# Expert tiles of a gated Flamingo block: rows loaded as they are and turned on TensorE, in place of transposing loads and separate loads of ids

## The chip, the cores and the metric

The kernel runs on one core of a Trainium2 chip. The metric is the device time in microseconds (us) of one execution; what is given is the median over the runs. Everything shown of the profile is from one profiled execution.

## The reference, cut to what matters

Two gated layers act on x of 32 sequences x 128 tokens x 128 channels, with a context of 32 x 77 x 128. Each layer is a cross-attention and a feed-forward, both added to x with a tanh gate. The last feed-forward is a mixture of 8 experts, of which each token uses its best two:

```python
gate_out = jnp.einsum('bsd,ed->bse', x, Wg)
top_v, top_i = jax.lax.top_k(gate_out, K)           # K = 2 of E = 8
probs = jax.nn.softmax(top_v, axis=-1)
for e in range(E):
    w_e = jnp.sum(probs * (top_i == e), axis=-1)
    h1 = jnp.einsum('bsd,hd->bsh', x, W1[e])        # D = 128 channels, H = 256
    h2 = jnp.einsum('bsd,hd->bsh', x, W2[e])
    y = jnp.einsum('bsh,dh->bsd', h1 * jax.nn.sigmoid(h1) * h2, W3[e])
    out = out + y * w_e[..., None]
```

## The kernel before

The program goes through a setup, the attention and feed-forward of layer 0, and `second_half`: the attention of layer 1 (`attention1`) and then the experts (`experts`). Each of the five engines runs its own list of instructions in order; semaphores are what orders one engine after another.

During the attention, GpSimd writes every finished token twice, once for each of its two experts, to a table in device memory, `w.tokens` (L1322, an indirect store). A row of the table has ROW = 272 fp16 numbers: the 128 channels as a high part, 128 as a low part (together they hold the number more exactly than fp16), and in the next two an int32 id, the row of `w.outputs` to which the result belongs. Rows of one expert lie together; the remaining rows hold an id out of bounds, which the last store skips.

The experts work on TILES = 39 tiles of T = 256 rows, all of one expert each. The row at which a tile begins and its expert come from a small table that VectorE computes last in the attention; SyncE and TensorE read one number of it per tile into a register (`value_load`). For tile n:

- SyncE (queue SP) issues a transposing load of the 256 rows (L1859) into `xt`, channels on partitions, a ring of RX = 4, and then a plain load of the ids (L1862) into `ids`, a ring of RI = 8. The load of ids n first waits until the scatter of tile n - 8 has landed, because its place in the ring is then free. Both loads are in one queue.
- TensorE, `rise(n)` (L1881): 12 matmuls with 256 columns make h1 and h2 in two PSUM banks, three of each in rotation. `fall(n - 3)` (L1893), LAG = 3 tiles later: 12 matmuls with 128 columns make y.
- ScalarE: `squash(n)` (L1912) the tanh of h1; `copy_out(n - 4)` (L1924) y to `y_rows`, a ring of RY = 6; `hidden_high(n - 1)` (L1918). In this order in each turn of its loop.
- VectorE: `hidden_low(n - 2)` (L1955), `halve(n)` (L1944), `hide(n)` (L1950).
- GpSimd: `send(n)` (L1984), two indirect stores of 128 rows each to `w.outputs`, at the ids. They count up `y_out`.

When all scatters have landed, SyncE loads `w.outputs` back in 8 pieces (L1870), VectorE adds them to x with their shares (L1962), and ScalarE's queue stores the result.

In the profile most buffers of this stage carry the name `layer_kv`: they are cut out of the memory that held the keys of the attention.

Of the kernel before, what the change touches and what calls it, by code (L numbers as in the profile page):

```python
# [5 lines left out]
FP16 = mybir.dt.float16  # L6
INT32 = mybir.dt.int32
UINT32 = mybir.dt.uint32
UINT8 = mybir.dt.uint8
ALU = mybir.AluOpType  # L10
ACT = mybir.ActivationFunctionType
AX = mybir.AxisListType

B, S, D = 32, 128, 128
C = 77
H = 16
# [8 lines left out]
T = 256  # L25
ROW = 2 * 128 + 16
TILES = (2 * B * S + E * (T - 1)) // T
# [8 lines left out]
WS = 64.0  # L36
# [1781 lines left out]

def experts(m, a, w, bank, keys):
    LAG = 3  # L1820
    RX, RI, RY, RB = len(w.x_in), len(w.id_in), len(w.y_out), len(w.both_in)
    RH, RW = 3, 6
    ids = m.sb("ids", [S, RI, T // S, 2], FP16)
    at = [0]

    def within_keys(count, length, dt=FP32):

        size = count * length * (1 if dt == FP16 else 2)
        view = keys[:, at[0]:at[0] + size]
        at[0] += size  # L1830
        return (view if dt == FP16 else view.bitcast(FP32)).rearrange("p (n k) -> p n k", n=count)

    xt = within_keys(RX, 2 * T, FP16).rearrange("p n (i s) -> p n i s", i=2)
    tanh, half, hidden = (within_keys(n, MH * T).rearrange("p n (j s) -> p n j s", j=MH) for n in (2, 2, RH))
    hidden_h, hidden_l = (within_keys(RW, MH * T, FP16).rearrange("p n (j s) -> p n j s", j=MH) for _ in range(2))
    y_rows = within_keys(RY, T // S * D).rearrange("p n (r d) -> p n r d", d=D)
    both = w.ctx[:].rearrange("p (n c i) d -> p n c i d", n=RB, i=2)
    (h_done, tanhed, halved, hid_in, hid_hi, hid_lo, y_done, y_copied, summed, finished) = (
        m.sem(n) for n in ("h_done", "tanhed", "halved", "hid_in", "hid_hi", "hid_lo", "y_done", "y_copied", "summed",
                           "finished"))  # L1840
    x_in, id_in, y_out, both_in, stored = w.x_in, w.id_in, w.y_out, w.both_in, w.stored
    h1 = [bank[i][:, :].rearrange("p (j s) -> p j s", s=T) for i in range(3)]
    h2 = [bank[3 + i][:, :].rearrange("p (j s) -> p j s", s=T) for i in range(3)]
    y = [bank[6 + i][:, 0:T // S * D].rearrange("p (r d) -> p r d", d=D) for i in range(2)]
    SENDS = 16 * (T // S)

# [4 lines left out]
    def sync(sp):  # L1851
        sp.wait_ge(w.tabled, 2)
        for sent in w.sent:
            sp.wait_ge(sent, 16 * B)
        for n in range(TILES):
            row = sp.value_load(w.table[0:1, 0, n:n + 1], min_val=0, max_val=ROWS - T)
            if n >= RX:
                sp.wait_ge(h_done, n - RX + 1)
            sp.dma_start_transpose(xt[:, n % RX], w.tokens[bass.ds(row, T), 0:2 * D]).then_inc(x_in[n % RX], 16)  # L1859
            if n >= RI:  # L1860
                sp.wait_ge(y_out[(n - RI) % RY], SENDS * ((n - RI) // RY + 1))
            sp.dma_start(ids[:, n % RI], w.tokens[bass.ds(row, T), 2 * D:2 * D + 2].rearrange("(r p) c -> p r c", p=S),  # L1862
                         ).then_inc(id_in[n % RI], 16)
        for i in range(RY):
            sp.wait_ge(y_out[i], SENDS * used(RY, i, TILES))
        back = w.outputs.rearrange("(b s i) d -> s b i d", s=S, i=2)
        for k in range(NCH):
            if k >= RB:
                sp.wait_ge(finished, k - RB + 1)
            sp.dma_start(both[:, k % RB], back[:, CH * k:CH * k + CH]).then_inc(both_in[k % RB], 16)  # L1870

    def tensor(pe):
        def rise(n, first):
            pe.wait_ge(x_in[n % RX], 16 * (n // RX + 1))
            if n >= 3:
                pe.wait_ge(hid_in, n - 2)
            for dst, i in ((h1[n % 3], 0), (h2[n % 3], 1)):
                for j in range(MH):
                    wh, wl = (x[:, i, bass.ds(first + j, 1), :].rearrange("p o h -> p (o h)") for x in (w.moeh, w.moel))
                    for k, (wt, x) in enumerate(((wh, 0), (wl, 0), (wh, 1))):  # L1880
                        last = pe.matmul(dst[:, j], wt, xt[:, n % RX, x], start=k == 0, stop=k == 2)  # L1881
            last.then_inc(h_done, 1)

        def fall(n, first):
            pe.wait_ge(hid_lo, n + 1)
            if n >= 2:
                pe.wait_ge(y_copied, n - 1)
            for r in range(T // S):
                rows = slice(S * r, S * r + S)
                for j in range(MH):  # L1890
                    wh, wl = (x[:, bass.ds(first + j, 1), :].rearrange("p o d -> p (o d)") for x in (w.w3h, w.w3l))
                    for k, (x, wt) in enumerate(((hidden_h, wh), (hidden_h, wl), (hidden_l, wh))):
                        last = pe.matmul(y[n % 2][:, r], x[:, n % RW, j, rows], wt, start=j == 0 and k == 0,  # L1893
                                         stop=j == MH - 1 and k == 2)
            last.then_inc(y_done, 1)

        def expert(n):
            return pe.value_load(w.table[0:1, 1, n:n + 1], min_val=0, max_val=MH * (E - 1))

        pe.wait_ge(w.tabled, 2)  # L1900
        for n in range(TILES + LAG):
            if n < TILES:
                rise(n, expert(n))
            if n >= LAG:
                fall(n - LAG, expert(n - LAG))

    def scalar(act):
        def squash(n):
            act.wait_ge(h_done, n + 1)
            if n >= 2:  # L1910
                act.wait_ge(halved, n - 1)
            act.activation(tanh[:, n % 2], h1[n % 3], ACT.Tanh, scale=0.5 / WS).then_inc(tanhed, 1)  # L1912

        def hidden_high(n):
            act.wait_ge(hid_in, n + 1)
            if n >= RW:
                act.wait_ge(y_done, n - RW + 1)
            act.activation(hidden_h[:, n % RW], hidden[:, n % RH], ACT.Copy).then_inc(hid_hi, 1)  # L1918

        def copy_out(n):  # L1920
            act.wait_ge(y_done, n + 1)
            if n >= RY:
                act.wait_ge(y_out[n % RY], SENDS * (n // RY))
            act.activation(y_rows[:, n % RY], y[n % 2], ACT.Copy, scale=w.moe_out[:]).then_inc(y_copied, 1)  # L1924

        for n in range(TILES + LAG + 1):
            if n < TILES:
                squash(n)
            if n >= LAG + 1:
                copy_out(n - LAG - 1)  # L1930
            if 1 <= n < TILES + 1:
                hidden_high(n - 1)
        for k in range(NCH):
            rows = slice(CH * k, CH * k + CH)
            act.wait_ge(finished, k + 1)
            act.dma_start(a["out"].rearrange("b s d -> s b d")[:, rows], w.X[:, rows]).then_inc(stored, 16)
        act.wait_ge(stored, 16 * NCH)

    def vector(dve):
        def halve(n):  # L1940
            dve.wait_ge(tanhed, n + 1)
            if n >= 2:
                dve.wait_ge(hid_in, n - 1)
            dve.scalar_tensor_tensor(half[:, n % 2], tanh[:, n % 2], 1.0, h1[n % 3], ALU.add, ALU.mult).then_inc(halved, 1)  # L1944

        def hide(n):
            dve.wait_ge(halved, n + 1)
            if n >= RH:
                dve.wait_ge(hid_lo, n - RH + 1)
            dve.scalar_tensor_tensor(hidden[:, n % RH], half[:, n % 2], 1.0 / (WS * WS), h2[n % 3], ALU.mult,  # L1950
                                     ALU.mult).then_inc(hid_in, 1)

        def hidden_low(n):
# [25 lines left out]
    def gpsimd(pool):  # L1979
        def send(n):  # L1980
            pool.wait_ge(y_copied, n + 1)
            pool.wait_ge(id_in[n % RI], 16 * (n // RI + 1))
            for r in range(T // S):
                pool.indirect_dma_start(w.outputs, bass.IndirectOffsetOnAxis(ap=ids[:, n % RI, r].bitcast(UINT32), axis=0),  # L1984
                                        y_rows[:, n % RY, r], None, bounds_check=2 * B * S - 1,
                                        oob_is_err=False).then_inc(y_out[n % RY], 16)

        for n in range(TILES):
            send(n)
# [36 lines left out]
def flamingo(nc, a):  # L2026

    with ExitStack() as stack:
# [3 lines left out]
        w = Weights()  # L2032
# [32 lines left out]
        def sems(name, count):  # L2065
            return [stack.enter_context(nc.semaphore(f"{name}{i}")) for i in range(count)]

        w.cleared, w.stored, w.tabled, w.shared = (sems(name, 1)[0] for name in ("cleared", "stored", "tabled", "shared"))
        w.sent, w.doubled, w.x_in, w.id_in, w.y_out, w.both_in = (
            sems(name, count) for name, count in (("sent", 2), ("doubled", 2), ("x_in", 4), ("id_in", 8), ("y_out", 6), ("both_in", 4)))  # L2070

        with ExitStack() as ctx_stack:
            w.ctx = ctx_stack.enter_context(nc.sbuf_tensor("ctx", [S, B, D], FP32))
# [55 lines left out]
```

## Time and profile before

| | us |
|---|---|
| median of 3 runs (lowest, highest) | 1317.5 (1317.34, 1319.68) |
| the profiled execution, its own time | 1318.74 |
| its span, from first to last instruction | 1316.9 |
| first load of the experts issued | 1155.43 |
| first `rise` starts | 1158.31 |
| last `rise` starts | 1275.25 |
| last scatter issued | 1290.38 |

Times in views count from the start of the span. PE is TensorE's matmuls, PEld its weight loads, DVE VectorE, ACT ScalarE, POOL GpSimd, SPq SyncE's queue of DMA issues. "layer_kv L1912" is the instruction of line 1912 that writes layer_kv. "issue" is idle time for which the profile shows no wait.

### The profile page before, as it was taken

Reading aid. Unit: us, or ns where it says so; the run is one execution under the profiler, and the core shown is the slowest. Engines: PE = TensorE matmul, PEld = TensorE weight load, DVE = VectorE, ACT = ScalarE, POOL = GpSimd, SP = SyncE. Lnnn points to the kernel's source line nnn. Section 1 sums busy time; section 2 is a strip of 40 time slices with the busy share of each in tenths; the row PEclk is TensorE's granted clock in tenths of the full one; section 3 lists DMA queues with packets and bytes.
Section 4 is the critical chain, followed back from the end, with each engine's and each line's share of the span. In section 5 each row is a group of like instructions: output and inputs, shape, how many; then the busy total and the mean of one; then the engine's idle time right before and its main releaser. Section 6 shows DMA issues by size and latency. Waiting matters only on the chain.

```text
span 1316.9 us, 36339 instructions
## 1 busy us (share of the span) xinstructions
PE 1024.1 (78%) x13317; PEld 805.0 (61%) x13317; DVE 875.7 (66%) x2471; ACT 857.1 (65%) x1791; POOL 891.0 (68%) x1065
## 2 busy tenths in 40 slices
PE   0569899985886459999999999989999992067770
PEld 0445677772554248888787777868777782046650
DVE  5789788885886866666666666656666661146655
ACT  0559899882664548888787877868777782034440
POOL 1170799992676727667688888898888897626661
PEclk9959555556998579999999999999999995589995
DMA  9995000000122001111212113131121212133336
GB/s 218 253 284 120 8 17 15 16 17 4 41 41 49 1 0 34 31 30 30 46 34 50 35 36 56 30 63 26 41 48 34 55 34 49 46 62 83 81 69 192
DMA packets 210049, 78.38 MB, mean 60 GB/s; under 512 B 149663, under 2 KB 206154, under 8 KB 209883
## 3 DMA queue, kind: packets, MB, share of 16 engines
q1 hardware_dynamic: 190075, 61.96, 22.3%
q0 software_dynamic: 4544, 8.67, 2.4%
q10 hardware_dynamic: 15264, 5.51, 1.7%
q8 instruction: 108, 1.77, 0.5%
q14 instruction: 58, 0.48, 0.1%
HBM read 14.15 MB, written 30.47 MB: 34 GB/s over the span
## 4 chain that ended last, share of the span: by engine, by line
PE 38%; POOL 9%; issue 5%; DVE 4%; SPq 3%; DMA 2%; ACT 2%; POOLq 0%; DVEq 0%; ACTq 0%
PE bank L1402 9%; PE bank L1448 5%; PE bank L1881 4%; PE bank L1434 3%; PE bank L1430 3%; PE bank L1431 3%; PE bank L1432 3%; PE bank L1472 3%; PE bank L1419 2%; PE bank L1893 2%; SPq L1382 2%; POOL tokens L1322 2%; POOL attention_pl_c L1223 2%; POOL attention_pl_l L1223 2%; DVE X L1962 1%
## 5 line engine op out<-in xcount | busy, mean ns | idle before, releaser
L1665 DVE TENSOR_REDUCE attention_negmax<-bank 128x2 f16<-128x410 f32 x256 | 137.8, 579 | 164.6 <-PE bank L1419 164.6
L1223 POOL TENSOR_TENSOR attention_pl_l<-attention_probs_l,attention_ph_l 128x512 f16<-128x512 f32 x128 | 148.3, 1158 | 96.5 <-ACT attention_ph_l L1547 94.7
L636 POOL TENSOR_TENSOR attention_probs_l<-attention_probs,attention_probs_h 77x512 f16<-77x512 f32 x128 | 145.3, 1152 | 52.8 <-ACT attention_probs_h L718 48.6
L1223 POOL TENSOR_TENSOR attention_pl_c<-attention_probs_c,attention_ph_c 77x512 f16<-77x512 f32 x128 | 147.7, 1154 | 0.0
L1984 POOL DMA_INDIRECT outputs<-layer_kv,experts_ids x78 | 78.9, 1011 | 59.4 <-ACT layer_kv L1924 42.8
L1402 PE MATMUL bank<-layer_kv,ah 128*128 128x128 f16 x1024 | 108.6, 220 | 11.9 <-PEq L2097 11.8
L1434 PEld LDWEIGHTS bank<-identh,attention_negmax 128*128 128x128 f16 (+1 forms) x1024 | 83.3, 107 | 55.8 <-issue 0.2
L1448 PE MATMUL bank<-attention_vh_l,attention_ph_l 128*128 128x65 f16 x512 | 96.0, 195 | 17.9 <-POOL attention_pl_c L1223 17.9
L1659 DVE SCALAR_TENSOR_TENSOR attention_tl<-bank,attention_th 128x512 f16<-128x512 f32 x128 | 87.9, 687 | 29.4 <-ACT attention_th L1538 29.4
L1402 PE MATMUL bank<-v1h,layer_kv 128*128 128x256 f16 (+1 forms) x512 | 106.3, 275 | 1.4 <-DVE attention_vl_c L1672 1.3
L1547 ACT ACTIVATE attention_probs_l<-bank 128x512 f32<-128x512 f32 x128 | 76.2, 595 | 38.2 <-PE bank L1434 36.4
L1434 PE MATMUL bank<-identh,attention_negmax 128*128 128x128 f16 (+1 forms) x1024 | 98.9, 219 | 0.0
L1430 PE MATMUL bank<-attention_th,layer_kv 128*128 128x512 f16 (+1 forms) x256 | 97.2, 380 | 1.2 <-issue 1.0
L1431 PE MATMUL bank<-attention_th,layer_kv 128*128 128x512 f16 (+1 forms) x256 | 97.1, 379 | 0.0
L1432 PE MATMUL bank<-attention_tl,layer_kv 128*128 128x512 f16 (+1 forms) x256 | 97.0, 379 | 0.0
L1448 PE MATMUL bank<-attention_vh_c,attention_ph_c 77*128 77x65 f16 x512 | 96.1, 196 | 0.0
L1448 PE MATMUL bank<-attention_vl_l,attention_ph_l 128*128 128x65 f16 x512 | 96.0, 193 | 0.0
L1448 PE MATMUL bank<-attention_vh_c,attention_pl_c 77*128 77x65 f16 x512 | 95.9, 193 | 0.0
L1448 PE MATMUL bank<-attention_vh_l,attention_pl_l 128*128 128x65 f16 x512 | 95.8, 193 | 0.0
L1448 PE MATMUL bank<-attention_vl_c,attention_ph_c 77*128 77x65 f16 x512 | 95.8, 192 | 0.0
L1402 PE MATMUL bank<-layer_kv,al 128*128 128x128 f16 x512 | 94.0, 220 | 0.0
L1402 PEld LDWEIGHTS bank<-layer_kv,ah 128*128 128x128 f16 x1024 | 84.4, 98 | 12.7 <-issue 12.2
(365 smaller groups left out, 4024.3 us busy)
## 6 DMA issues: line engine op xcount, KB each, us to landing
tokens<-blank SPq DMA_DIRECT2D x1, 18360.0 KB, 71.0
ctx<-outputs SPq DMA_DIRECT2D x8, 512.0 KB, 5.3
X<-in_x SPq DMA_DIRECT2D x4, 512.0 KB, 9.7
attention_pay<-attention_pay SPq DMA_DIRECT2D x8, 256.0 KB, 2.7
out<-X ACTq DMA_DIRECT2D x8, 256.0 KB, 4.9
attention_turned_h<-attention_heads_h SPq DMA_TRANSPOSE x96, 2.2
attention_turned_l<-attention_heads_l SPq DMA_TRANSPOSE x96, 2.4
outputs<-layer_kv,experts_ids POOLq DMA_INDIRECT x78
```

The lines of the kernel that those rows point to most:

```text
L636: pool.tensor_tensor(probs_l[:, n % SLOTS], probs[:, n % 2], probs_h[:, n % SLOTS], ALU.subtract).then_inc(p_split, 1)
L1223: last = pool.tensor_tensor(low[:, g % 2], whole[:, g % 2], high[:, g % 2], ALU.subtract)
L1402: last = pe.matmul(dst, x, y, start=i == 0, stop=i == 2)
L1430: pe.matmul(dst, kh, th[:, g], start=True, stop=False)
L1431: pe.matmul(dst, kl, th[:, g], start=False, stop=False)
L1432: pe.matmul(dst, kh, tl[:, g], start=False, stop=False)
L1434: last = pe.matmul(dst[:, h], negmax[:, g, h:h + 1].broadcast_to([S, width]), w.identh[:], start=False, stop=h == HG - 1)
L1448: last = pe.matmul(mix[:, h], x, y, start=i == 0, stop=i == len(products) - 1)
L1547: last = act.activation(dst[:, g % 2], by_key_l, ACT.Exp)
L1659: dve.scalar_tensor_tensor(tl[:, g].rearrange("p h s -> p (h s)"), bank[0][:, :], 1.0 / AS, th[:, g].rearrange("p h s -> p (h s)"), ALU.mu ...
L1665: last = dve.tensor_reduce(negmax[:, g, 2 * i:2 * i + 2], score[i], AX.X, ALU.max, negate=True)
L1984: pool.indirect_dma_start(w.outputs, bass.IndirectOffsetOnAxis(ap=ids[:, n % RI, r].bitcast(UINT32), axis=0), y_rows[:, n % RY, r], None, ...
```

## The change

The transposing loads and the loads of ids are replaced by one plain load of whole rows per tile, 256 rows of 544 bytes, into `rows`, a ring of 8 tiles with tokens on partitions. The ids stay in it, and `send` takes them from there. A new function `turn(n)` on TensorE multiplies the four 128x128 blocks of a tile by the identity, which puts channels on partitions in one of two PSUM banks; a new function `channels(n)` on ScalarE copies that bank (512 columns) to `xt`, which now is a ring of 4 in the memory of `w.ah`, no longer used then. Both run two tiles ahead of `rise`. To free two banks, h1 and h2 have two banks each in place of three. The ring of `hidden_h` and `hidden_l` has 4 places in place of 6, and the separate `ids` buffer is gone.

```diff
@@ experts, sync @@
             row = sp.value_load(w.table[0:1, 0, n:n + 1], min_val=0, max_val=ROWS - T)
             if n >= RX:
-                sp.wait_ge(h_done, n - RX + 1)
-            sp.dma_start_transpose(xt[:, n % RX], w.tokens[bass.ds(row, T), 0:2 * D]).then_inc(x_in[n % RX], 16)
-            if n >= RI:
-                sp.wait_ge(y_out[(n - RI) % RY], SENDS * ((n - RI) // RY + 1))
-            sp.dma_start(ids[:, n % RI], w.tokens[bass.ds(row, T), 2 * D:2 * D + 2].rearrange("(r p) c -> p r c", p=S),
-                         ).then_inc(id_in[n % RI], 16)
+                sp.wait_ge(turned, n - RX + 1)
+                sp.wait_ge(y_out[(n - RX) % RY], SENDS * ((n - RX) // RY + 1))
+            sp.dma_start(rows[:, n % RX], w.tokens[bass.ds(row, T), :].rearrange("(r p) c -> p r c", p=S)).then_inc(rows_in[n % RX], 16)
@@ experts, tensor @@
+        def turn(n):
+            pe.wait_ge(rows_in[n % RX], 16 * (n // RX + 1))
+            if n >= 2:
+                pe.wait_ge(x_ready, n - 1)
+            for i in range(2):
+                for r in range(T // S):
+                    last = pe.matmul(by_channel[n % 2][:, i, S * r:S * r + S], rows[:, n % RX, r, D * i:D * i + D], w.identh[:],
+                                     start=True, stop=True)
+            last.then_inc(turned, 1)
+
         def rise(n, first):
-            pe.wait_ge(x_in[n % RX], 16 * (n // RX + 1))
-            if n >= 3:
-                pe.wait_ge(hid_in, n - 2)
+            pe.wait_ge(x_ready, n + 1)
+            if n >= 2:
+                pe.wait_ge(hid_in, n - 1)
...
         pe.wait_ge(w.tabled, 2)
+        for n in range(2):
+            turn(n)
         for n in range(TILES + LAG):
+            if n + 2 < TILES:
+                turn(n + 2)
             if n < TILES:
                 rise(n, expert(n))
@@ experts, scalar @@
+        def channels(n):
+            act.wait_ge(turned, n + 1)
+            if n >= RT:
+                act.wait_ge(h_done, n - RT + 1)
+            act.activation(xt[:, n % RT], by_channel[n % 2], ACT.Copy).then_inc(x_ready, 1)
...
+        for n in range(2):
+            channels(n)
         for n in range(TILES + LAG + 1):
+            if n + 2 < TILES:
+                channels(n + 2)
             if n < TILES:
                 squash(n)
@@ experts, gpsimd, send @@
-            pool.wait_ge(id_in[n % RI], 16 * (n // RI + 1))
+            pool.wait_ge(rows_in[n % RX], 16 * (n // RX + 1))
```

## Rows read from the trace of the kernel before

**Rows 1.** Busy time by windows: window, us, PE PEld DVE ACT POOL, PEclk, DMA, GB/s.
```profile
1195.00:1205.00 10.00, 8.01 (x81) 6.18 (x79) 6.61 (x11) 4.44 (x9) 6.82 (x7) 1.00 0.40 85
```

**Rows 2.** Chain that ended last, its pieces in the stage: start us, us, what.
```profile
1155.43 1.24 SPq L1859
...
1269.07 1.48 PE bank L1881 x12
...
1275.25 1.50 PE bank L1881 x12
...
1290.38 2.13 DMA outputs<-layer_kv,experts_ids
1292.62 3.54 DMA ctx<-outputs
```

**Rows 3.** Waits of the stage: us in total, times, longest us.
```profile
PE bank L1881 <- DMA layer_kv<-tokens: 17.7, 4, 15.8
```

**Rows 4.** Timeline of all engines, mid-stage: scatter 9 and the load of ids 17.
```profile
1203.03 0.98 POOL L1984 DMA_INDIRECT outputs<-layer_kv,experts_ids  x1 [0.30 <-issue]
...
1205.84 0.40 SPq L1862 DMA_DIRECT2D experts_ids<-tokens  x1
```

**Rows 5.** The same timeline, from rise(18) to the load of ids 22.
```profile
1213.36 0.28 PE L1881 MATMUL bank<-layer_kv,moeh 128*128 128x256 f16 x1 [0.50 <-issue]
...
1214.88 0.60 ACT L1912 ACTIVATE layer_kv<-bank 128x512 f32<-128x512 f32 x1 [1.77 <-PE bank L1881]
...
1215.11 0.23 PE L1893 MATMUL bank<-w3h,layer_kv 128*128 x1 [0.27 <-issue]
...
1215.37 0.47 ACT L1924 ACTIVATE layer_kv<-bank,moe_out 128x256 f32<-128x256 f32 x1
...
1215.86 0.22 PE L1893 MATMUL bank<-w3h,layer_kv 128*128 x1
...
1216.23 0.69 DVE L1950 SCALAR_TENSOR_TENSOR layer_kv<-layer_kv,bank 128x512 f32<-128x512 f32 x1
...
1216.39 0.28 PE L1881 MATMUL bank<-layer_kv,moeh 128*128 128x256 f16 x1 [0.31 <-issue]
...
1216.61 0.98 POOL L1984 DMA_INDIRECT outputs<-layer_kv,experts_ids  x1 [0.84 <-ACT layer_kv L1924]
...
1217.89 0.98 POOL L1984 DMA_INDIRECT outputs<-layer_kv,experts_ids  x1 [0.30 <-issue]
...
1220.32 0.39 SPq L1862 DMA_DIRECT2D experts_ids<-tokens  x1
```

**Rows 6.** The same timeline at the start of the stage, tiles 0 and 1.
```profile
1156.87 0.42 SPq L1862 DMA_DIRECT2D experts_ids<-tokens  x1
1158.04 1.24 SPq L1859 DMA_TRANSPOSE layer_kv<-tokens  x1
...
1158.31 0.39 PE L1881 MATMUL bank<-layer_kv,moeh 128*128 128x256 f16 x1 [15.81 <-DMA layer_kv<-tokens]
...
1161.08 0.60 ACT L1912 ACTIVATE layer_kv<-bank 128x512 f32<-128x512 f32 x1 [22.45 <-PE bank L1881]
...
1169.78 0.28 PE L1881 MATMUL bank<-layer_kv,moeh 128*128 128x256 f16 x1 [0.30 <-issue]
...
1173.06 0.99 POOL L1984 DMA_INDIRECT outputs<-layer_kv,experts_ids  x1 [19.97 <-ACT layer_kv L1924]
```

**Rows 7.** DMA issues of the stage: KB each, median us from issue to landing.
```profile
experts_ids<-tokens SPq DMA_DIRECT2D x39, 1.0 KB, 1.9
attention_pay<-attention_pay SPq DMA_DIRECT2D x2, 256.0 KB, 2.6
```

**Rows 8.** Instructions of the stage grouped by line and shape.
```profile
L1918 ACT ACTIVATE layer_kv<-layer_kv 128x512 f16<-128x512 f32 x39 | 24.5, 629 | 0.2 <-DVE layer_kv L1950 0.2
```

**Rows 9.** Windows of half a microsecond, TensorE alone: window, us, PE, clock, DMA, GB/s.
```profile
1281.50:1282.00 0.50, 0.43 (x8) 1.00 0.40 131
...
1284.50:1285.00 0.50, 0.00 (x0) 0.83 0.00 0
```

More of the change, by code:

```diff
@@ L1820, in experts @@
     LAG = 3
-    RX, RI, RY, RB = len(w.x_in), len(w.id_in), len(w.y_out), len(w.both_in)
-    RH, RW = 3, 6
-    ids = m.sb("ids", [S, RI, T // S, 2], FP16)
+    RX, RY, RB = len(w.rows_in), len(w.y_out), len(w.both_in)
+    RH, RW = 3, 4
     at = [0]
@@ L1831, in within_keys @@
         return (view if dt == FP16 else view.bitcast(FP32)).rearrange("p (n k) -> p n k", n=count)
-    xt = within_keys(RX, 2 * T, FP16).rearrange("p n (i s) -> p n i s", i=2)
+    rows = within_keys(RX, T // S * ROW, FP16).rearrange("p n (r c) -> p n r c", c=ROW)
+    xt = w.ah[:].rearrange("p (n i r) d -> p n i (r d)", i=2, r=T // S)
+    RT = H * D // (2 * T)
     tanh, half, hidden = (within_keys(n, MH * T).rearrange("p n (j s) -> p n j s", j=MH) for n in (2, 2, RH))
@@ L1837, in experts @@
     both = w.ctx[:].rearrange("p (n c i) d -> p n c i d", n=RB, i=2)
-    (h_done, tanhed, halved, hid_in, hid_hi, hid_lo, y_done, y_copied, summed, finished) = (
-        m.sem(n) for n in ("h_done", "tanhed", "halved", "hid_in", "hid_hi", "hid_lo", "y_done", "y_copied", "summed",
+    (turned, x_ready, h_done, tanhed, halved, hid_in, hid_hi, hid_lo, y_done, y_copied, summed, finished) = (
+        m.sem(n) for n in ("turned", "x_ready", "h_done", "tanhed", "halved", "hid_in", "hid_hi", "hid_lo", "y_done", "y_copied", "summed",
                            "finished"))
-    x_in, id_in, y_out, both_in, stored = w.x_in, w.id_in, w.y_out, w.both_in, w.stored
-    h1 = [bank[i][:, :].rearrange("p (j s) -> p j s", s=T) for i in range(3)]
-    h2 = [bank[3 + i][:, :].rearrange("p (j s) -> p j s", s=T) for i in range(3)]
+    rows_in, y_out, both_in, stored = w.rows_in, w.y_out, w.both_in, w.stored
+    h1 = [bank[i][:, :].rearrange("p (j s) -> p j s", s=T) for i in range(2)]
+    h2 = [bank[2 + i][:, :].rearrange("p (j s) -> p j s", s=T) for i in range(2)]
+    by_channel = [bank[4 + i][:, :].rearrange("p (i s) -> p i s", s=T) for i in range(2)]
     y = [bank[6 + i][:, 0:T // S * D].rearrange("p (r d) -> p r d", d=D) for i in range(2)]
@@ L1872, in tensor @@
     def tensor(pe):
+        def turn(n):
[7 more added lines that the diff above has]
+            last.then_inc(turned, 1)
         def rise(n, first):
-            pe.wait_ge(x_in[n % RX], 16 * (n // RX + 1))
-            if n >= 3:
-                pe.wait_ge(hid_in, n - 2)
-            for dst, i in ((h1[n % 3], 0), (h2[n % 3], 1)):
+            pe.wait_ge(x_ready, n + 1)
+            if n >= 2:
+                pe.wait_ge(hid_in, n - 1)
+            for dst, i in ((h1[n % 2], 0), (h2[n % 2], 1)):
                 for j in range(MH):
@@ L1880, in rise @@
                     for k, (wt, x) in enumerate(((wh, 0), (wl, 0), (wh, 1))):
-                        last = pe.matmul(dst[:, j], wt, xt[:, n % RX, x], start=k == 0, stop=k == 2)
+                        last = pe.matmul(dst[:, j], wt, xt[:, n % RT, x], start=k == 0, stop=k == 2)
             last.then_inc(h_done, 1)
@@ L1911, in squash @@
                 act.wait_ge(halved, n - 1)
-            act.activation(tanh[:, n % 2], h1[n % 3], ACT.Tanh, scale=0.5 / WS).then_inc(tanhed, 1)
+            act.activation(tanh[:, n % 2], h1[n % 2], ACT.Tanh, scale=0.5 / WS).then_inc(tanhed, 1)
         def hidden_high(n):
@@ L1943, in halve @@
                 dve.wait_ge(hid_in, n - 1)
-            dve.scalar_tensor_tensor(half[:, n % 2], tanh[:, n % 2], 1.0, h1[n % 3], ALU.add, ALU.mult).then_inc(halved, 1)
+            dve.scalar_tensor_tensor(half[:, n % 2], tanh[:, n % 2], 1.0, h1[n % 2], ALU.add, ALU.mult).then_inc(halved, 1)
         def hide(n):
@@ L1949, in hide @@
                 dve.wait_ge(hid_lo, n - RH + 1)
-            dve.scalar_tensor_tensor(hidden[:, n % RH], half[:, n % 2], 1.0 / (WS * WS), h2[n % 3], ALU.mult,
+            dve.scalar_tensor_tensor(hidden[:, n % RH], half[:, n % 2], 1.0 / (WS * WS), h2[n % 2], ALU.mult,
                                      ALU.mult).then_inc(hid_in, 1)
@@ L1981, in send @@
             pool.wait_ge(y_copied, n + 1)
-            pool.wait_ge(id_in[n % RI], 16 * (n // RI + 1))
+            pool.wait_ge(rows_in[n % RX], 16 * (n // RX + 1))
             for r in range(T // S):
-                pool.indirect_dma_start(w.outputs, bass.IndirectOffsetOnAxis(ap=ids[:, n % RI, r].bitcast(UINT32), axis=0),
+                pool.indirect_dma_start(w.outputs, bass.IndirectOffsetOnAxis(ap=rows[:, n % RX, r, 2 * D:2 * D + 2].bitcast(UINT32), axis=0),
                                         y_rows[:, n % RY, r], None, bounds_check=2 * B * S - 1,
@@ L2068, in flamingo @@
         w.cleared, w.stored, w.tabled, w.shared = (sems(name, 1)[0] for name in ("cleared", "stored", "tabled", "shared"))
-        w.sent, w.doubled, w.x_in, w.id_in, w.y_out, w.both_in = (
-            sems(name, count) for name, count in (("sent", 2), ("doubled", 2), ("x_in", 4), ("id_in", 8), ("y_out", 6), ("both_in", 4)))
+        w.sent, w.doubled, w.rows_in, w.y_out, w.both_in = (
+            sems(name, count) for name, count in (("sent", 2), ("doubled", 2), ("rows_in", 8), ("y_out", 6), ("both_in", 4)))
         with ExitStack() as ctx_stack:
```

## Prediction

> **What bounds the kernel now.** I read the windows first. The change touches only the stage of the experts, and there TensorE is busy 8.0 of 10 us at the full granted clock, the other engines less [rows 1]. The chain of waits says the same: it runs through `rise` and `fall` from the first tile to the last, then through GpSimd's last scatters, the load of the results and VectorE's sum [rows 2]. One tile costs 3.09 us: rise(18) starts at 1213.36 and rise(38) at 1275.25, 61.89 us for 20 tiles [rows 2, 5]. Of it 1.5 us are `rise`, 1.0 `fall`, and twice about 0.3 us lie idle in front of them [rows 2, 5].
>
> Then the waits. TensorE waited 17.7 us for transposing loads, but 15.8 of these are the one wait for the first tile, behind the end of the attention [rows 3]. So the loads that the change removes cost the steady state next to nothing. They can give back at most the other 1.9 us.
>
> Last I followed one tile through the timeline, because the change moves a wait. Tile 14: squash(18) starts at 1214.88, copy_out(14) at 1215.37, its two scatter instructions at 1216.61 and 1217.89, and the load of ids 22, which waits for them to land, at 1220.32 [rows 5]. This load is wanted by send(22) only, far later, and the transposing load queued behind it is that of tile 23. The reader should see that the path has room today: it is not what TensorE waits for.
>
> **What the change removes and adds.** Per tile SyncE loses a transposing issue of 1.24 us; it had been beside TensorE's work [rows 2]. TensorE gets 4 matmuls with 128 columns. Twelve of that shape start over 0.75 us (1215.11 to 1215.86), 0.068 us each; after the last start 0.53 us pass until the next `rise` starts (1216.39) [rows 5]. So from the start of a `turn` to the start of the `rise` behind it I count 3 x 0.068 + 0.53 = 0.73 us, and to TensorE's own work a tile adds 4 x 0.068 = 0.27 us, up to 0.42 if the two semaphore waits in front show. ScalarE gets one copy of 512 columns; its copy of this size takes 0.63 us [rows 8]. It is released 0.43 us after the `turn` starts and is done by 1.2 us, before squash(n) can start at 0.73 + 1.52 = 2.25 us. It is hidden, and would cost its 0.63 us only if squash had to wait behind it.
>
> The gap ahead of `rise` deserves a look, as the 0.73 us rest on it. The row shows 0.31 us in which TensorE is idle after 12 matmuls, where the register is read [rows 5]. The Trainium skill, "TensorE: Matmul & The Clock Gate", table of specifications, gives the engine a queue 64 deep with a partial reorder window, so by that rule the matmuls of `turn` could run while the sequencer reads ahead, and a `turn` would cost 0.42 us; my sum would be 15 x 0.31 = 4.7 us lower. The row has 12 matmuls in that very place and still the gap, so I keep 0.73.
>
> Two banks in place of three for h1 and h2 cost nothing: hide(18) is over at 1216.92, 3.56 us after rise(18) began [rows 5], and rise(20) comes 6.2 us after it. With that cover gone rise(n + 2) would wait for hide. The same holds for `xt` (freed by rise(n - 4)) and for `hidden_h` with 4 places: tile n - 4 has gone through fall(n - 4) a loop turn before.
>
> **The wait that is moved.** Row load n now waits for the scatter of tile n - 8, as ids n did. But now TensorE needs it at turn(n), which stands before rise(n - 2), while scatter n - 8 hangs on squash(n - 4). Tile 22 at today's pace: rise(20) starts near 1219.6, so turn(22) would want its rows at 1218.8; the scatter of tile 14 frees the ring at 1220.32, and only then is the load issued [rows 5]. It comes some 4 us late. TensorE waits in its order, and rise(20), fall(17), squash(20), copy_out(16) and send(16) wait behind it, which is what row load 24 waits for. That closes a ring over two tiles, whose length sets the pace. From turn(m) to turn(m + 2):
>
> - start of `turn` to start of `rise`: 0.73 [rows 5]
> - `rise` to `squash`: 1214.88 - 1213.36 = 1.52 [rows 5]
> - `squash` to `copy_out`: 0.49; its 0.47; to the first scatter instruction 0.77; to the second 1.28 [rows 5]
> - second scatter instruction to the load it releases: 2.43 [rows 5]; bounds 2.24, from 1290.38 to 1292.62 at the end [rows 2], and 2.81, from 1203.03 to 1205.84 [rows 4]
> - load issued to landed: no row of 139 KB exists (256 x 544 bytes). The ids, 256 pieces but 1 KB, take 1.9, and the first load of results, 512 KB, 3.54 [rows 2, 7]. Between them by size: 1.9 + 1.64 x 139 / 512 = 2.35; a 256 KB copy with 2.6 fits [rows 7]. Bounds 1.9 and 3.54
> - landed to first matmul: the last scatter landed at 1290.38 + 2.13 = 1292.51 and what it released began 0.11 later [rows 2]. For TensorE I take 0.15, bounds 0 and 0.3.
>
> Sum 10.19 us for two tiles, 5.1 us for one. TensorE's own work for two tiles is 2 x 3.45 = 6.9, so it would stand idle 3.3 us in each ring turn. GpSimd needs 2 x 2.57 = 5.1 and isn't a limit.
>
> **The whole.** The first row load is issued at 1155.43 as now [rows 2]. Each next one follows 1.17 us later, the pace from an ids load to the next load (1156.87 to 1158.04) [rows 6]. turn(0) starts at 1157.9, turn(2), which stands ahead of rise(0), at 1160.3, rise(0) at 1161.1, 2.8 us later than before. From rise(0) to rise(4) was 11.5 us, from there to send(0) 3.3 us [rows 6]; four turns and four missing waits for transposing loads about balance, I take 12.0 + 3.3 + 0.2. send(0) at 1176.6, turn(8) at 1176.6 + 1.28 + 2.43 + 2.35 + 0.15 = 1182.8. Turns 8 to 38 are 15 ring turns of 10.19 = 152.9: turn(38) at 1335.7, rise(36) at 1336.4. Before it started at 1269.07 [rows 2]. What follows holds no more turns and goes as before: GpSimd's last scatters and the sum. So the span grows by 67.3 us to 1384.2, the execution from 1318.7 to 1386.0; the median lies 1.2 us under the profiled one, so 1385 us.
>
> Bounds: the load 15 x (-0.45 or +1.19), the scatter 15 x (-0.19 or +0.38), the last step 15 x 0.15 either way, `turn` 15 x -0.31: low end about 1369, high end about 1411 with all together. Taking the load's two ends as the main ones, the range of this case is 1371 to 1403.
>
> **Rivals.**
> - The ring decides, and TensorE's clock falls. The granted clock fell from full to half about 2.9 us after a last matmul (busy until 1281.9, fall near 1284.8) [rows 9], and I forecast 3.3 us of idling per ring turn, in one piece. At half clock rise(0) took 2.77 us to its squash (1158.31 to 1161.08) and not 1.52 [rows 6]; with `turn` 1.4 us more per ring turn, if every one starts at half: 15 x 1.4 = 21, 1406 us. Against it: the two tiles of a ring turn may drift apart, so that the idling splits in two pieces of 1.65. Chance 0.17.
> - The ring wait is met in time, TensorE sets the pace. This needs a ring under 6.9 us, 3.3 less than my sum; no row gives that. Then 39 tiles x 0.27 to 0.42 = 11 to 16, + 2.8 at the start, - 1.9 of waits: near 1331. Chance 0.06.
> - Faster: the turns run in the idle 0.31 us ahead of `rise` [rows 5] and fill it, so that a tile costs 0.31 - 0.27 = 0.04 us less than now, 1.6 over all; the waits of 1.9 go too [rows 3], and as TensorE begins earlier, its clock rises sooner and takes back the 2.8 of the start: 1317.5 - 3.5 = 1314. It decides only if the gap is wholly filled and the ring is under 2 x 3.09 = 6.2 us, 4.0 less than my sum. Chance 0.02, and 0.01 for a balance with no change.
>
> Another page bears on this. "DMA: Bandwidth & Descriptors" in the Trainium skill, rules for kernel authors, says to issue a load early and wait late, since its fixed time is then hidden; by its fit of 2.0 us + bytes / 436e3 the row load is estimated at 2.3 us. No row has this load.
>
> **Chances and range.** Ring at full clock 0.74, ring at half clock 0.17, TensorE's pace 0.06, faster 0.02, same 0.01. The first is the forecast: 1385 us. The range 1370 to 1406 holds it and most of the second. Within 0.2% (2.6 us) two medians of this kernel can't be told apart. Slower by more: 0.97.
>
> **What would show it.** After: `rise` starts alternate, about 3.5 and 6.7 us apart, from tile 6 on; TensorE waits for the row load, some 15 times about 3.3 us, and SyncE waits for scatters before nearly each load from tile 8. The row load lands in 2.35 us. The clock column stays 1.00; if it shows 0.5 to 0.9, the first rival holds. ScalarE's new copy never delays `squash`. Wrong would be: no wait for rows at TensorE, or row loads issued earlier than 2.2 us after the scatter's second instruction.

## The result and the profile after

The changed kernel takes 1404.1 us (median; lowest 1397.0) against 1317.8 us for the kernel before: a ratio of 1.065, 95% interval 1.0631 to 1.0669. The forecast was 1385 us in a range of 1370 to 1406. One of its nine runs took 2579.3 us; it is left out of the ratio, and nothing on record says why it was so slow. The profiled execution of the changed kernel took 1399.95 us, with a span of 1398.2.

First the waits of the stage of the experts, from the view of waits of the changed kernel (us in total, times, longest us), TensorE's and then SyncE's queue:

```profile
PE bank L1878 <- DMA layer_kv<-tokens: 78.3, 21, 15.3
```
```profile
SPq L1861 <- DMA outputs<-layer_kv: 146.4, 31, 14.3
```

TensorE's wait for loads was 17.7 us, 15.8 of them for the first tile [rows 3]. The first tile's wait is much the same, 15.3. The other 63.0 us, in 20 waits, compare with 1.9 before, and they stand in front of L1878, the matmuls of `turn`. SyncE waits for scatters ahead of 31 row loads, which are tiles 8 to 38.

Then the chain that ended last, one way around in the middle of the stage (start us, us, what), in the changed kernel:

```profile
1243.81 0.61 PE bank L1878 x4
...
1244.68 2.65 PE bank L1890 x12
...
1247.85 0.48 ACT layer_kv L1943
...
1249.09 0.33 POOL outputs L2007
...
1250.37 2.17 DMA outputs<-layer_kv
...
1252.75 2.39 DMA layer_kv<-tokens
1255.14 0.05 issue
1255.18 0.61 PE bank L1878 x4
```

Every step of the forecast's ring is there in its order: turn, rise, ScalarE's copy of an earlier tile's y, the two scatter instructions of GpSimd, their landing, the row load, the turn two tiles later. It took 11.37 us; the forecast had 10.19. The excess is in the second line: `rise` takes 2.65 us where it took 1.48 [rows 2]. The clock shows why. Windows of half a microsecond, TensorE alone (window, us, PE busy, granted clock, DMA, GB/s), same kernel:

```profile
1241.50:1242.00 0.50, 0.17 (x4) 1.00 0.00 0
1242.00:1242.50 0.50, 0.00 (x0) 1.00 0.00 0
...
1243.50:1244.00 0.50, 0.19 (x3) 0.67 0.40 131
1244.00:1244.50 0.50, 0.41 (x4) 0.50 0.00 0
...
1246.50:1247.00 0.50, 0.50 (x5) 0.50 0.07 15
1247.00:1247.50 0.50, 0.50 (x9) 0.91 0.82 233
```

TensorE's last matmul ended near 1241.7, the clock fell from 2.4 to 1.2 GHz near 1243.7, just as the rows landed, and came back near 1247.1, shortly before `rise` was over at 1247.33. Over 10 us of the stage (PE, PEld, DVE, ACT, POOL, clock, DMA, GB/s) that looks like this, to be held against [rows 1]:

```profile
1240.00:1250.00 10.00, 6.64 (x56) 4.76 (x54) 3.96 (x6) 4.04 (x8) 3.06 (x4) 0.83 0.17 49
```

Every engine is busy for a smaller share of the time than before, and none is near 10 of 10 us: none of them is the limit. The row load, which no row of before could price, lands in 2.2 us (the DMA issues of the changed kernel; KB each, median us to landing):

```profile
layer_kv<-tokens SPq DMA_DIRECT2D x39, 136.0 KB, 2.2
```

### The profile page after: what moved, and what is told of

Same layout as the page of the kernel before. It is cut to its first block, busy times and chain, and to the rows that moved or that the text cites. A ratio compares the mean times of both kernels' runs of the same rounds, so it can differ in the third digit from the quotient of the medians.

```text
span 1398.2 us, 36719 instructions
## 1 busy us (share of the span) xinstructions
PE 1057.3 (76%) x13473; PEld 832.9 (60%) x13473; DVE 875.2 (63%) x2471; ACT 879.4 (63%) x1830; POOL 890.3 (64%) x1065
## 4 chain that ended last, share of the span: by engine, by line
PE 35%; POOL 9%; DMA 7%; issue 6%; DVE 4%; ACT 2%; SPq 2%; POOLq 0%; ACTq 0%; DVEq 0%
PE bank L1402 9%; PE bank L1448 5%; PE bank L1890 4%; PE bank L1434 3%; PE bank L1430 3%; PE bank L1431 3%; PE bank L1432 3%; PE bank L1472 3%; DMA outputs<-layer_kv 3%; DMA layer_kv<-tokens 3%; PE bank L1419 2%; POOL tokens L1322 2%; POOL attention_pl_c L1223 2%; SPq L1382 2%; POOL attention_pl_l L1223 1%
## 5 line engine op out<-in xcount | busy, mean ns | idle before, releaser
L2007 POOL DMA_INDIRECT outputs<-layer_kv x78 | 78.8, 1011 | 140.2 <-ACT layer_kv L1943 122.4
L1967 DVE SCALAR_TENSOR_TENSOR layer_kv<-layer_kv,bank 128x512 f32<-128x512 f32 x39 | 26.8, 687 | 135.4 <-ACT layer_kv L1931 135.3
```

## The experiments

The theory is the forecast's: row load n waits for the scatter of tile n - 8, and this wait closes a way around that spans two tiles. The rivals are that the engines' added work or the two PSUM banks set the pace, and, for the excess over the forecast, that the way around has another long step than the clock. Times are medians; ratios are to the kernel before, run beside them on the same chip.

### One place more, one place less

```diff
-("rows_in", 8)
+("rows_in", 9)      # ring9; ring7 has 7
```

> The changed kernel with 9 places in place of 8 in the ring of row loads; nothing else differs. Theory A, the ring of waits: row load n now waits for the scatter of tile n - 9, so that the way from a turn around to a turn spans three tiles in place of two. It takes 10.2 us at full clock, and TensorE's own work for three tiles is about 3 x 3.4 = 10.2, so TensorE sets the pace: 3.4 to 3.6 us a tile, 1328 to 1345 us in all, TensorE hardly waits for row loads, its clock stays near 1.00. Rival B, what was added or squeezed on the engines sets the pace (two banks in place of three for h1 and h2, ScalarE's copy, the turns): one place more changes nothing, 1404 us.

> The changed kernel with 7 places in the ring of row loads. Theory A: the way around spans one tile only, so each tile costs the whole 10.2 us at full clock or 11.4 with the clock fallen in each idle stretch. Turn 7 at about 1182, turn 38 31 x 11.4 = 353 us later, 1585 us in all (1550 at full clock). Rival B: no change, 1404 us.

With 9 places 1342.7 us, ratio 1.0177 (1.0157 to 1.0196). With 7 places 1586.9 us in its one run. One place more, room for one tile of 256 rows, saves 61 us; one place less costs 183. With 7 places the chain repeats once per tile (chain of waits, 7 places):

```profile
1204.80 0.61 PE bank L1878 x4
...
1216.05 0.61 PE bank L1878 x4
...
1227.49 0.61 PE bank L1878 x4
...
1398.53 0.61 PE bank L1878 x4
```

From 1204.80 to 1398.53 are 17 tiles, 11.40 us each. The way around has the same length as in the changed kernel, only now a single tile has to pay it. The engines have the same work in both kernels, so their work can't account for it. In one point the expectation missed: with 9 places TensorE still waits, 28.6 us in 14 waits, 15.4 of them for the first tile. Its tiles cost 3.78 us (start of squash 10 to squash 30, over 20), above TensorE's own pace: with three tiles to a way around the two lie so close together that a late landing shows. The clock fell too, once (one `rise` in the chain took 2.68 us, and the windows from 1240 to 1280 show 0.83 and 0.91). Here is a late landing, from the chain with 9 places:

```profile
1220.57 3.93 DMA outputs<-layer_kv
1224.70 2.16 DMA layer_kv<-tokens
```

### The same by the lead of the turns

```diff
-            if n + 2 < TILES:
-                turn(n + 2)
+            if n + 1 < TILES:
+                turn(n + 1)
```

and the same for `channels` on ScalarE; the ring stays at 8.

> The changed kernel with its ring of 8, but turn and the ScalarE copy run one tile ahead of rise in place of two. Theory A: turn(m) is then followed by rise(m - 1) and copy_out(m - 5), which frees the place of row load m + 3: three tiles on the way around as with 9 places, 3.4 to 3.6 us a tile and 1328 to 1345 us. Rival B: the engines have the same work and less lead to hide it, 1404 us or more.

1340.0 us, ratio 1.0155 (1.0135 to 1.0176). It is the time of 9 places without a place more. What costs is not the size of the ring but the distance between the tile whose scatter frees a place and the tile whose turn needs it.

### The clock

```diff
+            if n >= 8:
+                for _ in range(WARM):          # 16; warm24 has 24
+                    pe.matmul(by_channel[n % 2][:, 0, 0:S], w.identh[:], w.identh[:], start=True, stop=True)
             pe.wait_ge(rows_in[n % RX], 16 * (n // RX + 1))
```

The wait for `x_ready`, which stood behind the wait for the rows, now stands ahead of the added matmuls, since they write the same bank.

> The changed kernel, and ahead of each wait for a row load from tile 8 on TensorE makes 16 matmuls of the identity with itself, 128 columns, into the bank that the turn then overwrites. They are work that computes nothing; the output stays what it was. They take 1.1 us of an idle stretch, two per way around 2.2 of 3.3. Theory A with the clock as the whole of the miss: the granted clock stays at or near 1.00, the way around shrinks from 11.3 us to 10.2, 1385 to 1390 us although TensorE has more to do. Rival C, the way around is longer than forecast for another reason (the scatter or the load lands later, a queue): the clock may rise, the time stays at 1404 or grows.

1393.9 us, ratio 1.0581 (1.0553 to 1.0608): TensorE has 496 matmuls more to do, and the kernel is 10 us faster. Its chain in a part where the clock stayed at 1.00:

```profile
1246.85 0.40 PE bank L1881 x4
...
1247.76 1.50 PE bank L1893 x12
...
1252.30 2.26 DMA outputs<-layer_kv
...
1254.76 2.27 DMA layer_kv<-tokens
1257.03 0.05 issue
1257.08 0.40 PE bank L1881 x4
```

`rise` is back at 1.50 us and the way around is 10.23 us, the forecast's 10.19. But windows of 20 us show the clock at 0.83 to 0.91 in five of eight, so only part of the gain came. Hence a second run with more.

> As the kernel with 16 added matmuls ahead of each turn, but 24 of them, about 1.5 us at full clock, so that two of them nearly fill the idle 3.3 us of a way around. With 16 the way around was 10.2 us where the clock stayed at 1.00, but in part of the stage the clock still fell, and the time came down by only 10 us. Theory A with the clock: now it stays at 1.00 through the stage and the time is 1385 to 1390 us. If the added work itself already sets the pace, the way around is over 10.5 us at full clock and the time 1392 or more.

1393.8 us, ratio 1.058 (1.0563 to 1.0598): no better, and the expectation of 1385 to 1390 missed. The clock is better but not at 1.00 throughout: windows of 20 us show 1.00 in five of eight and 0.91 in three. The first ways around are 10.1 us (1191.26 to 1201.39, to 1211.50), as theory A has it. Later ones are up to 11.7, of these only two with a slower `rise`. Most of the others have a late landing in them, of a scatter or of a row load (chain of waits, 24 matmuls):

```profile
1247.85 3.39 DMA outputs<-layer_kv
1251.44 2.38 DMA layer_kv<-tokens
...
1282.49 3.83 DMA outputs<-layer_kv
```

A scatter that mostly lands in 2.26 us took 3.39 and 3.83, and row loads took up to 3.12 against a median of 2.2. In the chain of the changed kernel the scatters of this stretch took 2.17 to 2.71. Over the 15 ways around of this run (1180.04 to 1343.33) I add up some 8 us of longer landings and 2.6 us of slower `rise`; together they exceed 15 times 10.13 by 11.3 us. So the added matmuls take away most of the clock's share, and it comes back as later landings.

The traces show what the late landings have in common: the engines' own instructions are loaded by DMA as well. Below are the queues while the late scatter of 1282.49 was under way (1282.49 to 1286.32), and while the punctual one of 1294.82 was (to 1297.08); packets, MB, share of the 16 DMA engines:

```profile
q0 software_dynamic: 64, 0.13, 10.9%
q8 instruction: 1, 0.02, 2.2%
```
```profile
q0 software_dynamic: 64, 0.13, 17.9%
```

The instruction transfer, one piece of 16384 bytes, ran from 1283.87 to 1285.24, and the scatter's last piece of 4096 bytes started at 1285.22. With 9 places a scatter that took 4.53 us shows the same: instruction piece 1287.10 to 1288.59, a piece of the scatter at 1288.57. The chains of the changed kernel and of six of the runs (7 and 9 places, shorter lead, 16 and 24 matmuls, ids apart) hold 213 landings of scatters and row loads. Of these 154 had no instruction transfer beside them, and took 2.06 to 2.62 us; 59 had one, and 32 of them took more than 2.7, up to 4.53. More matmuls are also more instructions to load: from 1170 to 1350 us queue 8 carried 10 instruction transfers in the changed kernel, 14 with 16 added matmuls and 16 with 24. That the instruction transfer is what delays the landing is read from these times; no run varied the instructions alone.

### Ids loaded by themselves again

```diff
             if n >= RX:
                 sp.wait_ge(turned, n - RX + 1)
-                sp.wait_ge(y_out[(n - RX) % RY], SENDS * ((n - RX) // RY + 1))
-            sp.dma_start(rows[:, n % RX], ...).then_inc(rows_in[n % RX], 16)
+            sp.dma_start(rows[:, n % RX, :, 0:2 * D], ...).then_inc(rows_in[n % RX], 16)
+            if n >= RI:
+                sp.wait_ge(y_out[(n - RI) % RY], SENDS * ((n - RI) // RY + 1))
+            sp.dma_start(ids[:, n % RI], ...).then_inc(w.id_in[n % RI], 16)
```

> The changed kernel with 8 places, but the ids loaded by themselves again into a ring of 8, behind the row load in the same queue as in the kernel before; a row load then waits for its turn alone. Theory A with the queue in it: row load n + 1 stands behind ids n, which waits for scatter n - 8, so the way around spans three tiles and has SyncE's issue of ids and its address read on it, 1.2 us more: (10.2 or 11.4 + 1.2) / 3 = 3.8 to 4.2 us a tile, 1342 to 1357 us. Rival D, only the sharing of one place by rows and ids is what costs: 1328 to 1334.

1351.2 us, ratio 1.0245 (1.0219 to 1.0271). The wait now belongs to the ids alone, as in the kernel before, and still the kernel is 33 us slower than that one: the next row load stands behind the wait in SyncE's queue. A tile costs 4.21 us (squash 10 to squash 30), at the upper end of the 3.8 to 4.2 expected. The queue carries the wait over, so the rival that only the shared place costs has fallen.

### Twelve places, and the register read

Room for 12 places comes from moving `hidden_l` to the memory of `w.al`:

```diff
-("rows_in", 8)
+("rows_in", 12)
-    hidden_h, hidden_l = (within_keys(RW, MH * T, FP16)... for _ in range(2))
+    hidden_h = within_keys(RW, MH * T, FP16).rearrange("p n (j s) -> p n j s", j=MH)
+    hidden_l = w.al[:].rearrange("p (n j r) d -> p n j (r d)", j=MH, r=T // S)
```

> The changed kernel with 12 places in the ring of row loads (hidden_l moves to the memory of w.al to make room). Theory A: the way around now spans six tiles, 10.2 to 12 us against six times TensorE's own 3.4; no wait for row loads is left and the pace is TensorE's, 3.09 + 0.27 to 0.42. That is 1328 to 1334 us. With 9 places it was 1342.7, with waits of 1 to 2 us left because single loads and scatters landed a microsecond or more late. Rival B: something else of the change costs these last 20 us over before, then 12 places are as 9, 1340 us or more.

1325.7 us, ratio 1.0051 (1.0034 to 1.0068): the whole of the added work, the two banks included, costs 0.5% once the ring is deep enough. A tile costs 3.24 us against 3.10 in the kernel before (both from squash 10 to squash 30). The timeline with 12 places shows where a turn's matmuls went:

```profile
1213.26 0.23 PE L1903 MATMUL bank<-w3h,layer_kv 128*128 x1 [0.28 <-issue]
...
1214.10 0.39 PE L1879 MATMUL bank<-identh,layer_kv 128*128 128x128 f16 x4
...
1214.68 0.28 PE L1891 MATMUL bank<-ah,moeh 128*128 128x256 f16 x1 [0.19 <-issue]
```

The turn follows `fall` without a gap, and the idle time before `rise` is 0.19 us where it was 0.31 [rows 5]. So the turn seems to lie partly in the time of the register read. That raised the question what the other gap, 0.28 us ahead of `fall`, is:

```diff
+        first = {}
...
-                rise(n, expert(n))
+                first[n] = expert(n)
+                rise(n, first[n])
             if n >= LAG:
-                fall(n - LAG, expert(n - LAG))
+                fall(n - LAG, first.pop(n - LAG))
```

> As with 12 places, and TensorE reads the expert of a tile once, for rise, and keeps the register for fall three tiles later: one register read less per tile. If the idle 0.3 us ahead of fall are the read, 39 x 0.25 to 0.3 = 10 to 12 us go: 1318 to 1323, about the time of before. If they are the semaphore waits or the end of the tile's last matmul, nothing changes: 1328 to 1334.

> The kernel before, with only the kept register. If the read is the gap, TensorE's pace falls from 3.09 to 2.8 us a tile, but there the load of ids n waits for the scatter of tile n - 8 ahead of the next transposing load, SyncE needs 2.56 us a tile and GpSimd 2.57, so part may be lost again: 1307 to 1313 us. If the read is not the gap: 1318 to 1320.

With 12 places 1302.8 us, ratio 0.9883 (0.9867 to 0.9900); in the kernel before 1309.1 us, ratio 0.9929 (0.9913 to 0.9946). Both are faster than the kernel before, and with 12 places by more than I expected: 22.9 us from one read per tile, not 10 to 12. The timeline with 12 places and the kept register:

```profile
1210.03 0.28 PE L1891 MATMUL bank<-ah,moeh 128*128 128x256 f16 x1
...
1211.35 0.22 PE L1903 MATMUL bank<-w3h,layer_kv 128*128 x1
...
1212.02 0.39 PE L1879 MATMUL bank<-identh,layer_kv 128*128 128x128 f16 x4
...
1212.50 0.28 PE L1891 MATMUL bank<-ah,moeh 128*128 128x256 f16 x1
```

The gap ahead of `fall`, whose read is gone, has vanished. The gap ahead of `rise`, whose read is still made, is absent in the tile shown and in about half of the others. The view of waits, 1160 to 1280 us, has this with 12 places:

```profile
PE bank L1903 <- issue: 10.3, 34, 0.4
PE bank L1891 <- issue: 7.6, 35, 0.4
```

and with the kept register, where L1903 (`fall`) has no such line any more:

```profile
PE bank L1891 <- issue: 4.0, 17, 0.4
```

That is 13.9 us less idling. The rest is time that this view doesn't call idle: from the last matmul of `rise` to the first of `fall` it was 0.55 us from start to start (1212.71 to 1213.26) and is 0.11 now (1211.24 to 1211.35), so that a gap shown as 0.28 cost 0.44. Why the read ahead of `rise` often costs nothing now isn't shown; that it is made while earlier matmuls are still waiting in front of it would fit. The next limit is GpSimd. Its tile costs 2.57 us, and the stage runs at 2.55 (squash 10 to 30). In the kernel before with the kept register it runs at 2.81, and there the transposing loads hold it up, 20 waits (view of waits, 1180 to 1300 us):

```profile
PE bank L1881 <- DMA layer_kv<-tokens: 16.5, 20, 2.6
```

SyncE's queue is the reason: from 1205 to 1223 us the chain runs only through what SyncE does, mostly 1.21 us for issuing a transposing load, 0.44 for the ids, and the reads of the row. Waits for scatters aren't it: in the whole stage 3 loads of ids have one, 3.7 us in all.

So with the register kept in both, the kernel with plain row loads is 6 us faster after all (1302.8 against 1309.1), but only with a deep enough ring.

## Why the prediction was right, and where its sizes were off

- **That the kernel gets slower, and by which mechanism**: right. 31 row loads wait for scatters, TensorE waits at `turn`, the way around spans two tiles. Places 7, 8, 9 and 12 give 1587, 1404, 1343 and 1326 us, and one tile less of lead does what one place more does.
- **The start**: turn(8) was forecast at 1182.8 and began at 1182.1. In part this is luck: rise(0) began at 1162.56, 1.5 us later than forecast, and send(0) at 1175.81, 0.8 earlier.
- **The way around** (the one from 1243.81): each step away from TensorE fits. Squash to first scatter 1249.09 - 1247.36 = 1.73 (1.73 forecast), the next 1.28 (1.28), its landing 2.38 (2.43), the row load to the turn 2.43 (2.50). From turn to rise it was 0.87 (0.73). The term that was mis-sized is "`rise` to `squash`": 2.68 us and not 1.52, for the clock had fallen. That is 1.16 of the 1.18 us by which this way around was over the sum.
- **The whole**: 15 ways around at 10.19 were to be 152.9 us, turn(8) to turn(38). They took 1350.4 - 1182.1 = 168.3. These 15.4 us, less 0.7 each for the earlier start and for a shorter end, are the 14.0 us between the forecast span of 1384.2 and the measured 1398.2.
- **The clock rival** was therefore what happened, not the case that had the chance of 0.74 and gave the 1385 us: 1406 us were forecast for it, with a chance of 0.17. The range held the result because its upper end had been set to take in this rival. I took 2.9 us from a last matmul to the fall from [rows 9] and expected 3.3 us of idling, but held it likelier that the tiles drift apart. That was the step that failed. The `squash` starts show the tiles in pairs, some 3 and 8 us apart (1250.64, 1258.86, 1262.04, 1270.59), where 3.5 and 6.7 were forecast for `rise`. In place of 15 waits of about 3.3 us TensorE had 14 of 3.2 to 5.1 us and 6 shorter ones, 2 of them at the start; only around 1240 did the tiles drift apart for a few rounds. In this trace the clock fell 2.0 us after the last matmul, and then the idle stretches suffice. That the clock carries the excess is shown only in part: at full clock the way around measured 10.23 us, but the whole kernel with the clock at 0.97 on average (24 added matmuls, 1182 to 1345 us) came to 1393.8 and not to 1385. Most of that difference are the late landings told above.
- **The cost of a turn on TensorE**, 0.27 to 0.42 us a tile in the free-running case: too high, 0.14 measured (3.24 against 3.10). With 12 places it is 0.58 us from the start of a turn to the start of `rise` (1214.10 to 1214.68). The rule that the prediction cites from the Trainium skill ("TensorE: Matmul & The Clock Gate", table of specifications), of a queue 64 deep, gave 0.42 there and my reading of the gap 0.73; the measured value lies midway and bears out neither. After a wait for rows it was 0.87, and 0.91 and 0.86 at full clock (with 16 added matmuls).
- **The row load** was forecast at 2.35 us and landed in 2.2. The prediction's other estimate, 2.3, comes from a fit that the Trainium skill ("DMA: Bandwidth & Descriptors", anatomy of one DMA) gives for DMAs issued by GpSimd; this one is issued by SyncE, and the fit comes close all the same.
- **The range** has a slip in it: the load's low end alone gives 1385 - 15 x 0.45 = 1378, not 1371. It changed nothing, since the result lies near the other end.
- **TensorE's pace as a rival**, 1331 us: with 12 places 1325.7. That ScalarE's copy and the two banks cost nothing fits this too; neither was tried by itself.

## What to carry to other kernels

When two things share a place in a ring, the place is free only when the later user is done, and the wait moves to the earlier user: count from the release to the next need in tiles, and multiply by the pace. If the way around in time is longer, a place more, or a step less of lead, spreads it over one tile more: 11.4 us a tile with 7 places, 5.7 with 8. A wait that had room in one position of a queue has none when the load behind it is needed five tiles sooner.

Look at gaps that return per tile before counting work into them. Here the 0.3 us of idling ahead of two groups of matmuls went with the register reads. Keeping the register halves these reads, and that was worth 9 us in the kernel before and 23 in the changed one with 12 places.

## What the runs showed of the hardware that I had not expected

- TensorE's granted clock fell to 1.2 GHz 2.0 us after a last matmul (1241.7 to 1243.7), against 2.9 in [rows 9], and the stage, with some 3 us of idling in each 11.4, ran at a mean of 0.80 (1182 to 1350 us). 496 matmuls of no use brought it to 0.93 (1182 to 1345 us) and made the kernel 10 us faster.
- One register read less per tile took away the gap ahead of `fall` and half of the gaps ahead of `rise`, and the gap ahead of `fall`, shown as 0.28 us, cost 0.44 from matmul start to matmul start.
- The same scatter of 128 rows mostly lands after 2.1 to 2.3 us, but after 3.4 to 4.5 in single cases (rows above). All landings over 2.7 us in the chains of these runs, 32 of 213, had an instruction transfer of the core beside them. With 9 places such landings keep the kernel above TensorE's pace.
